# Score products of the tile after next moved from ahead of the output projection to behind it, in a cross-attention and expert kernel

**Trace summary.** The page is one execution under the profiler, slowest core; times in us unless marked ns, Lnnn a source line. Parts: engine busy times, 40 slices in busy tenths (PEclk is TensorE's granted clock), DMA queues, the critical chain, the costliest instruction groups (busy, mean ns, idle before and its releaser), DMA issues.

```text
span 919.2 us, 16909 instructions
## 1 busy us (share of the span) xinstructions
PE 869.1 (95%) x5416; PEld 699.1 (76%) x5417; DVE 728.2 (79%) x1028; ACT 432.1 (47%) x761; POOL 640.5 (70%) x833
## 2 busy tenths in 40 slices
PE   5999999999999999999999999999972799999997
PEld 3777788887888788887888788887851588888885
DVE  5999888787888888787878888788985777777774
ACT  4645555555656455554556455554546122222221
POOL 3688677595768667686768667586567477777774
PEclk9999999999999999999999999999997799999999
DMA  9511432434242433424242433423188699999992
GB/s 341 195 40 55 142 112 87 128 94 137 70 128 83 148 101 97 128 90 142 70 128 74 156 92 107 128 82 93 61 289 262 201 283 293 290 282 295 291 287 77
DMA packets 123123, 141.59 MB, mean 154 GB/s; under 512 B 16128, under 2 KB 89376, under 8 KB 120992
## 3 DMA queue, kind: packets, MB, share of 16 engines
q1 hardware_dynamic: 111296, 104.69, 36.5%
q0 software_dynamic: 11360, 35.66, 12.1%
q10 hardware_dynamic: 384, 0.21, 0.1%
HBM read 90.18 MB, written 51.90 MB: 155 GB/s over the span
## 4 chain that ended last, share of the span: by engine, by line
PE 86%; DVE 7%; POOL 2%; issue 2%; DMA 1%; SPq 1%; ACT 0%; DVEq 0%; POOLq 0%
PE pS L1429 27%; PE pA L1710 20%; PE pA L1429 19%; PE pS L1487 7%; PE pA L1510 6%; PE pT L1498 5%; PE pS L1455 1%; POOL wf_hl L310 1%; DVE s L1281 1%; DVE row L1277 1%; DVE s L1272 1%; DVE row L1287 1%; DVE wf_hl L310 1%; DMA wk_raw<-in_wk 1%; POOL y_biased L1045 0%
## 5 line engine op out<-in xcount | busy, mean ns | idle before, releaser
L1710 PE MATMUL pA<-wf_hl,x_hi 128*128 x560 | 141.3, 395 | 21.6 <-ACT x_hi L1651 19.3
L1272 DVE TENSOR_TENSOR s<-pS,bias 128x1024 f32<-128x1024 f32 x64 | 77.8, 1216 | 80.6 <-PE pS L1487 80.0
L1710 PEld LDWEIGHTS pA<-wf_hl,x_hi 128*128 128x128 f32 x560 | 106.8, 191 | 44.7 <-issue 22.4
L1060 POOL TENSOR_TENSOR s<-s,row 128x1024 f32<-128x1024 f32 x64 | 121.7, 1902 | 2.3 <-DVE row L1292 2.3
L1176 ACT CAST ot_hi<-pA 128x512 fp32r<-128x512 f32 x64 | 37.6, 587 | 178.3 <-PE pA L1510 178.1
L1036 POOL TENSOR_SCALAR y_mom<-y_mom 128x1 f32<-128x1 f32 x64 | 13.8, 216 | 146.2 <-DVE y_mom L1312 144.8
L1651 ACT CAST x_hi<-x2t 128x512 fp32r<-128x512 f32 x70 | 43.5, 621 | 151.1 <-PE pA L1710 143.1
L1429 PE MATMUL pA<-wo_hi,ot_hi 128*128 128x512 f32 x256 | 108.8, 425 | 5.9 <-DVE ot_lo L1296 5.9
L1281 DVE SCALAR_TENSOR_TENSOR s<-row,s 128x1024 f32<-128x1024 f32 x64 | 105.9, 1654 | 2.2
L1429 PE MATMUL pS<-xt_hi,wq_hi 128*128 128x512 f32 x256 | 104.4, 408 | 2.3 <-DVE wq_lo L1332 2.3
L1632 POOL DMA_INDIRECT out_dram<-y,scatter_rows x70 | 79.8, 1140 | 37.7 <-issue 19.2
(11 more groups left out here) (126 smaller groups left out, 1919.1 us busy)
## 6 DMA issues: line engine op xcount, KB each, us to landing
xq<-x_scratch SPq DMA_DIRECT2D x280, 64.0 KB
xt_raw<-in_x_t SPq DMA_DIRECT2D x16, 1024.0 KB, 6.9
x<-in_x SPq DMA_DIRECT2D x64, 256.0 KB, 3.3
y_scratch<-y_biased SPq DMA_DIRECT2D x64, 256.0 KB, 2.1
x_scratch<-y_normal SPq DMA_DIRECT2D x64, 256.0 KB, 2.8
wf_hl<-in_wf SPq DMA_DIRECT2D x8, 1024.0 KB, 9.4
ctx_raw<-in_ctx_t SPq DMA_DIRECT2D x32, 128.0 KB, 2.8
mask_early<-in_mask SPq DMA_DIRECT2D x1, 1536.0 KB, 11.3
```

The lines of the kernel that those rows point to most:

```text
L1060: pool.tensor_tensor(p, p, h.row[:, t % h.c, 3, :].unsqueeze(2).broadcast_to([P, H, BK]), ALU.mult)\
L1272: dve.tensor_tensor(h.s_sb[:, t % h.c, :].rearrange("p (h k) -> p h k", h=H), pS[:, 0, :].rearrange("p (h k) -> p h k", h=H), h.bias[:, t ...
L1710: return pe.matmul(pA[:, r % 2, :], rows[:, r % 2, c * P:(c + 1) * P], w, start=first, stop=last)
```

**Starting point.**

| | before |
|---|---|
| time, median of 3 | 919.52 us |
| profiled execution, its own time | 920.99 us |
| span of the profiled execution | 919.2 us |
| TensorE busy (matmul) | 869.1 us, 95% |
| TensorE weight loads | 699.1 us, 76% |
| VectorE busy | 728.2 us, 79% |
| GpSimd busy | 640.5 us, 70% |
| ScalarE busy | 432.1 us, 47% |
| mean granted TensorE clock | 0.986 |

**Computes.**

```python
# x, ctx: (32, 256, 512); attention mask: (32, 256, 256); 16 heads of 32
def mha(Q, K, V, Wq, Wk, Wv, Wo, padding_mask, attention_mask):
    q, k, v = heads(Q @ Wq.T), heads(K @ Wk.T), heads(V @ Wv.T)
    scores = einsum('nhqd,nhkd->nhqk', q, k) / sqrt(32)
    scores = where(padding_mask & attention_mask, scores, -inf)
    attn = softmax(scores, axis=-1)
    attn = where(isnan(attn), 0.0, attn)
    return merge(einsum('nhqk,nhkd->nhqd', attn, v)) @ Wo.T

x = x + mha(layernorm(x), ctx, ctx, Wq, Wk, Wv, Wo, pad, mask)
idx = argmax(position_table @ sign(tile_sigs).T, axis=-1)      # one of 8 experts per position
x = x + (layernorm(x) @ W[idx].T + b[idx])
```

**Modification.** In each turn of TensorE's loop the scores of tile t+2 are issued after the output projection of t-1 and directly ahead of the value products of t; before, they stood between the transposes and the output projection. In VectorE's loop the residual addition of t-1 is issued ahead of the masking of the scores of t+2, where before it stood behind it. ScalarE, GpSimd and the DMA queues have the program that they had, and so has every buffer.

```diff
@@ short_vector, tiles()
                 for t in range(h.tiles):
                     if t + 1 < h.tiles:
                         row_sums(t + 1)
+                    if t > 0:
+                        residual(t - 1)
                     if t + 2 < h.tiles:
                         mask_scores(t + 2)
-                    if t > 0:
-                        residual(t - 1)
                     ot_low(t)
                     if t > 0:
                         y_moments(t - 1)
@@ short_tensor, tiles()
                 for t in range(h.tiles):
                     g, q = divmod(t, h.c)
                     transpose_p(t)
+                    if t > 0:
+                        project_o(t - 1)
                     if t + 2 < h.tiles:
                         scores(t + 2)
-                    if t > 0:
-                        project_o(t - 1)
                     weigh_v(t)
```

**Outcome.** Slower: a run takes 0.54% more time than it did.

The changed kernel takes 923.33 us (median of 10 runs, 920.72 to 927.96), the kernel before 919.17 us beside it (10 runs): a ratio of 1.0054, 95% interval 1.0037 to 1.0070. It is slower by about half a per cent.

The account below looks back on a forecast made before the run. The prediction took TensorE to set the pace in attention, about 41.5 us per group of four tiles; waits less savings, about 0.25 us net over 16 groups, added 4 us, giving 923.5 us, range 913 to 932.

Parts of the forecast that it names:

- One change of matrix shape fewer in a turn: TensorE, attention stage: one shape change a tile goes, saving 0.13 to 0.2 us a tile, 0.5 to 0.8 a group.
- The wait for the copy of P: Tile with the K transposes: ScalarE's first copy lands at 10.75 to 11.15 us, TensorE wants it at 10.3: 0.45 to 0.85.
- The wait for `ot_lo`: Tile with a single Q projection: output projection reached at 5.8 us, ot_lo ready at 6.0 to 6.4: wait 0.2 to 0.6.
- the way to a faster kernel: VectorE's third operation runs at its short value, waits nearly vanish, saved shape changes remain: 912 us; chance of faster 0.29.
- About 0.25 net over 16 groups: Attention stage: waits of 0.65 to 1.45 us a group against 0.5 to 0.8 saved, about 0.25 net: +4 us.

**Why the prediction was right in its number and wrong in two of its steps.**

The prediction was 923.5 us, slower, and 923.33 us was measured against 919.17 us before. That the number fits so well is luck: the forecast put the whole loss into the middle of the attention and none into its last turns, and the runs show the opposite. Two errors cancelled.

**The main cause.** Two costs, which the experiments tell apart, outweigh one saving. In the middle, behind the output projection, the scores of the tile after next are made about 3 us later, and their exponentials late with them. ScalarE, which works in order, stood idle until they could begin and then had K copies, a Q copy and y_normal (the normalised rows for the expert stage) to do before it copied the transposed P, for which TensorE's value products waited once in each group. The place of y_normal in that queue took away 6.2 us or more of the 7.6 that the new order saves over 12 groups of four tiles: with y_normal moved ahead of the exponentials the changed kernel went from 1.0054 to 0.9975 of the kernel before (916.92 us), and the 12 groups went from 496.4 to 490.3 us, where the kernel before takes 497.8. The same move in the kernel before changed nothing (1.0005). The second cost is the larger one: the last turns took 4.9 us more, which nothing paid for. With y_normal moved and the old order in the last five turns the kernel took 913.76 us, 0.9937 of the kernel before.

**One change of matrix shape fewer in a turn saves 0.13 to 0.2 us, 0.5 to 0.8 us a group: right.** With ScalarE's wait out, the four turns were shorter than before by 0.14, 0.17, 0.13 and 0.19 us, 0.63 a group and 7.6 over 12 groups. The step from the transposes went from 0.97 us, to the 64-row scores, to 0.79, to the 128-row projection. The Trainium skill, TensorEngine Tiling (Array Packing), section Key Properties, says that a change of tiling mode drains TensorE; the trace agrees in that one such change fewer is worth these 0.13 to 0.19 us.

**The wait for the copy of P, 0.45 to 0.85 us a group: the right place, too large.** The turn that holds it took 11.87 us, and 11.49 with the wait gone: 0.38 us. VectorE's third operation on the scores, the one that the exponentials wait for, took its short time, 1.22 us, in this place every time. So the exponentials began 5.08 us behind the scores, ahead of the forecast 5.35 to 5.75.

**The wait for `ot_lo`, the low part of the attention output that VectorE makes, in the turn behind the single Q projection, 0.2 to 0.6 us: mis-sized.** It came to 0.09 us on average (turns of 11.593 us, and 11.499 with y_normal moved), and to 0.18 us in the two other kernels with the new order in the middle and y_normal in its old place. The reason is the same short operation: its median was 1.67 us before and 1.22 after. The traces tie its length to GpSimd. In 12 of 48 middle turns, always behind the scores of the turn with V and K, it ran wholly under a GpSimd operation and took 2.01 us; in 29 it met none and took 1.22. The forecast took 1.44 to 2.07 us for it from the kernel before, where it took 1.22 to 2.17 in the middle. That it would run short was named in the forecast as the way to a faster kernel, 912 us. It did, and the kernel still lost, since the copy of P waited in ScalarE's queue all the same and the last turns were not in that sum either.

**"About 0.25 net over 16 groups": the step that failed.** The forecast's own terms, waits of 0.65 to 1.45 us against 0.5 to 0.8 saved, give 0.4 us a group between their middles, or 6.4 us over 16 groups; 0.25 was taken without a reason. In the profile the two waits came to 0.47 us a group against 0.63 saved. The middle therefore got shorter by 0.3 to 1.4 us over 12 groups, in the three kernels with the new order there and y_normal in its old place, where the forecast had it 3 us longer. And the last group, which the forecast counted like the others, is not like them: an extra cost there was put at nothing without a reason, and it is the 4.9 us. No projection for a later group stands there between the value products and the next output projection. So TensorE comes to that projection 3.2 to 3.4 us behind the start of the last scores, and `ot_lo`, which VectorE makes behind the masking of those scores, is ready 5.6 us behind it: three waits of 2.4 to 2.6 us. Each time TensorE's granted clock then fell, to a mean of 0.72 over six microseconds that hold the first of these projections, and the projection took 4.5 us in place of 3.0: most of its matmuls start 0.43 us apart, which is the lower level, 1.2 GHz. The kernel before had waits there too, but the new order made them longer: in turns 60 to 62 TensorE waited 5.5 us before (0.6, 1.4, 1.2 and 2.3) and 7.6 after, and one projection of 4.5 us became three. So of the 4.9 us about 2 are wait and 3 are the lower clock. Turns 56 to 62 took 65.0 us against 60.1. With the new order in the last five turns alone, and all others as before, the same stretch took 65.1 us and the kernel 924.45 us, 1.0078 of the kernel before. The Trainium skill, TensorE: Matmul & The Clock Gate, section What's actually happening, puts it that "the default state is throttled, and activity releases the throttle"; the trace agrees, since the last matmuls of the same projection start 0.23 us apart again.

**The last turns are not the whole story either.** With the order of before put back in them, the kernel still took 921.87 us, 1.0037. Its last turns took 62.7 us and not 60.1, since the turn ahead of them had made its scores late, and its middle gained only 0.3 us. Making `ot_lo` ahead of the masking in the last five turns gave nothing (923.17 us): the wait for ot_lo fell from 2.4 to 0.3 us, and the value products waited 1.9 us for the copy of P instead, and the transposes behind them 1.8 us for GpSimd.

What stays open: these stretches of the traces explain 3.5 to 4.6 us of slowdown, which agrees with the 4.2 measured, but differences of 1 to 4 us between executions outside them (the start of the kernel, the way from the attention to the experts, which took 26.6 to 31.0 us, and the expert stage) were not followed up. Why the wait for `ot_lo` went away in the middle together with y_normal is read from the traces only: VectorE's residual addition no longer waits 1.1 us for y_normal, so VectorE masks earlier, and its third operation, in the turn with one Q projection, took 1.22 us every time in place of 1.22 to 1.71.

**What to carry to other kernels.**

A product that is moved later on a full engine moves everything that hangs on it later, also on engines with 47% busy time: read those engines' queues in program order and look for work that stands between the late wait and what the full engine needs next. Put whatever is ready, such as y_normal here, into the idle time ahead of that wait; that turned a loss of 0.5% into a gain of 0.25%. And count the last turns of a pipeline apart, since the work that hides a wait in the steady state is missing there.

**What the runs showed of the hardware that was not expected.**

- The same VectorE operation, 128x1024 elements, took 1.22 us alone and 2.01 us where a GpSimd operation ran through it, with lengths between these where the two met in part. The new order changed which it was: in all 64 tiles this operation took 94.4 us in place of 105.9, a good half of the fall in VectorE's busy time from 728.2 to 708.5 us, with no instruction less.
- Waits of 2.4 to 2.6 us on TensorE were enough, in the sparse last turns, to bring the granted clock down; a projection of 12 matmuls then cost 1.5 us more. In the kernel before the clock fell there behind a wait of 2.3 us, and not behind one of 1.4. In the steady part, with one wait of 0.3 to 0.5 us in each group, the granted clock stayed at 1.00.
